# Later packing loads, a last inverse deviation on VectorE and ScalarE, and 32-column tiles for three groups of matmuls

**Profiler page.** How to read it: one execution, slowest core, us unless ns; L and a number is a source line. 1 busy time by engine, 2 the same in 40 slices (tenths; PEclk the granted TensorE clock), 3 DMA queues, 4 the chain that set the end, 5 groups by cost and what they waited for, 6 DMA issues and landing times.

```text
span 503.0 us, 8150 instructions
## 1 busy us (share of the span) xinstructions
PE 463.8 (92%) x3009; PEld 312.4 (62%) x3010; DVE 208.6 (41%) x607; ACT 140.7 (28%) x203; POOL 191.2 (38%) x336
## 2 busy tenths in 40 slices
PE   7999879989999989797947999999999999999995
PEld 3443425334443525142714889989999999899894
DVE  5877436667665646373631331131131131313211
ACT  1135344454535454437201220010010110102000
POOL 5742824465866271827474231101111111131212
PEclk9999999999999999899969999999999999999998
DMA  6998624542434252424115160060240340634000
GB/s 191 308 241 187 220 84 150 149 142 74 155 103 160 88 158 68 156 93 153 53 41 169 55 226 33 18 238 22 66 179 22 115 149 15 236 98 155 19 21 12
DMA packets 49950, 60.66 MB, mean 121 GB/s; under 512 B 4802, under 2 KB 40617, under 8 KB 49904
## 3 DMA queue, kind: packets, MB, share of 16 engines
q1 hardware_dynamic: 42224, 47.49, 31.1%
q0 software_dynamic: 3456, 7.35, 4.3%
q10 hardware_dynamic: 4224, 5.21, 3.4%
HBM read 31.79 MB, written 26.62 MB: 116 GB/s over the span
## 4 chain that ended last, share of the span: by engine, by line
PE 55%; DMA 24%; SPq 12%; issue 3%; POOL 3%; DVE 2%; ACT 1%; POOLq 0%; DVEq 0%; ACTq 0%
DMA strips<-shared 21%; PE tps L1719 11%; PE wk L1729 11%; PE tps L1739 11%; PE wk L1747 10%; SPq L438 6%; SPq L418 3%; SPq L429 3%; PE nat L1296 2%; PE wk L1350 2%; PE nat L1707 1%; PE nat L1417 1%; PE wk L1527 1%; POOL slot_rows L578 1%; PE wk L1475 1%
## 5 line engine op out<-in xcount | busy, mean ns | idle before, releaser
L669 POOL DMA_INDIRECT out_x<-attn_mem,dest x40 | 39.0, 975 | 182.6 <-DVE attn_mem L1261 179.9
L709 ACT ACTIVATE shared<-tps,mask_key 77x1024 f32<-77x1024 f32 x64 | 67.6, 1106 | 27.8 <-PE tps L1442 27.7
L941 DVE TENSOR_REDUCE rowmax<-nat 128x8 f32<-128x616 f32 x58 | 45.9, 791 | 49.2 <-PE nat L1417 49.2
L1729 PE MATMUL wk<-w_sb,shared 128*128 128x256 f32 x256 | 57.7, 379 | 0.0
L1719 PE MATMUL tps<-shared,w_sb 128*128 128x256 f32 x256 | 56.6, 379 | 0.8 <-ACT shared L812 0.8
L1739 PEld LDWEIGHTS tps<-shared,w_sb 128*128 128x128 f32 x480 | 56.0, 192 | 0.8
L1739 PE MATMUL tps<-shared,w_sb 128*128 128x128 f32 x480 | 56.0, 275 | 0.0
L1747 PE MATMUL wk<-w_sb,shared 128*128 128x256 f32 x240 | 54.3, 379 | 0.0
L1719 PEld LDWEIGHTS tps<-shared,w_sb 128*128 128x128 f32 x256 | 48.6, 190 | 7.5 <-issue 1.0
L1729 PEld LDWEIGHTS wk<-w_sb,shared 128*128 128x128 f32 x256 | 48.0, 190 | 6.2
L1417 PE MATMUL nat<-kblk,qT 64*128 64x308 f32 x232 | 46.3, 473 | 4.1 <-DVE rowmax L941 3.8
(11 more groups left out here) (195 smaller groups left out, 556.8 us busy)
## 6 DMA issues: line engine op xcount, KB each, us to landing
w_sb<-in_w SPq DMA_DIRECT2D x12, 1024.0 KB, 8.8
strips<-shared SPq DMA_DIRECT2D x28, 256.0 KB, 3.8
slot_rows<-zeros SPq DMA_DIRECT2D x1, 5340.0 KB, 30.4
x_sb<-slot_rows SPq DMA_DIRECT2D x7, 667.5 KB, 4.4
x_sb<-in_x SPq DMA_DIRECT2D x8, 512.0 KB, 8.8
w_sb<-in_w ACTq DMA_DIRECT2D x4, 1024.0 KB, 7.5
out_x<-base SPq DMA_DIRECT2D x8, 512.0 KB, 3.8
attn_mem<-strips SPq DMA_DIRECT2D x28, 128.0 KB
```

The lines of the kernel that those rows point to most:

```text
L669: pool.indirect_dma_start(out_rows, bass.IndirectOffsetOnAxis(ap=dest[n % 2][:, c:c + 1], axis=0), y_sb[n % 2][:, c, :], None, bounds_chec ...
L709: act.activation(probsT[0:SK, r % 2, 2 * i:2 * i + 2, :], tps[0:SK, 2 * i:2 * i + 2, :], ACT.Exp, bias=mask_key[:, g // GPB:g // GPB + 1]) ...
L941: dve.tensor_reduce(rowmax[:, j, :, m, :], nat_heads(g, k), AX.X, ALU.max).then_inc(rowmax_ready, 1)
L1729: last = pe.matmul(wk[(SC * n + c) % 2][:, 0:D], hidden[:, f, c * P:(c + 1) * P], w2_sb[n % 2][:, f, :], start=(f == 0), stop=(f == FC - 1))
```

**Old kernel.**

| | before |
|---|---|
| median of 3 runs | 507.38 us |
| profiled execution | 504.69 us, span 503.0 us |
| TensorE busy | 463.8 us (92%) |
| TensorE busy in 119 to 145 us (one attention group) | 25.80 of 26.00 us |
| TensorE busy in 197 to 224 us | 22.30 of 27.00 us |
| TensorE busy in 251 to 272 us (last group's tail) | 12.53 of 21.00 us |
| first transposes of the first expert start | 271.41 us |
| VectorE, ScalarE, GpSimd busy | 208.6, 140.7, 191.2 us |

**Reference program.**

```python
# B, S, D = 4, 1024, 256; 16 heads of 16; 77 keys; E = 8 experts, FF = 1024
q, k, v = split_heads(layernorm(x) @ Wq.T + bq), split_heads(ctx @ Wk.T + bk), split_heads(ctx @ Wv.T + bv)
probs = softmax(where(masked, -inf, q @ k.T / sqrt(16)))
x = x + (probs @ v) @ Wo.T + bo
t = layernorm(x).reshape(4096, 256)          # the second layernorm: 1 / sqrt(var + 1e-5)
p = softmax(t @ Wr); idx = argmax(p); pmax = max(p)
pos = position of the token among those of its expert; kept = pos < 640
y = relu(t @ W1[idx]) @ W2[idx]
x = x + where(kept, y * pmax, t)
```

**Change tried.** It has three parts. In SyncE's program the packed load of round k is issued after the gather and the store of round k + 1, and that of round 3 at the head of the next step, in front of `spread`. The inverse deviation of the last group is computed by a ScalarE square root, with a first one on other data ahead of it, then a VectorE reciprocal and a refinement of three VectorE operations, in place of GpSimd's six operations and two copies; the mean is copied by ScalarE. The matmuls of `query`, `natural_scores` and `project` are each cut into four that write 32 output partitions and use 32 columns of weights. Declarations of five semaphores are left out below.

```diff
@@ -165,7 +165,7 @@
         bn2 = sb("bn2", [P, TPG, 6])
         mv2 = sb("mv2", [P, TPG, 2])
         var1, y1, yy1, rstd1 = (sb(f"ln1_{i}", [P, TPG]) for i in range(4))
-        var2, y2, yy2, rstd2 = (sb(f"ln2_{i}", [P, TPG]) for i in range(4))
+        var2, y2, yy2, rstd2, std2 = (sb(f"ln2_{i}", [P, TPG]) for i in range(5))
 
 
         lgT = sb("lgT", [P, P])
@@ -457,6 +462,7 @@
 
             def step(m, l, a, n, c, r, o):
                 if has(r):
+                    pack_strips(r, 3)
                     spread(r)
                 if has(o) and o > 0:
                     store_base(o - 1)
@@ -464,9 +470,11 @@
                     for k in range(ROUNDS):
                         gather_sums(c, k)
                         store_strips(c, k)
-                        pack_strips(c, k)
+                        if k > 0:
+                            pack_strips(c, k - 1)
 
             pipeline(step)
+            pack_strips(LAST - 1, 3)
             spread(LAST - 1)
             store_base(LAST - 3)
             store_base(LAST - 2)
@@ -572,7 +580,11 @@
 
             def dispatch(g):
 
-                wait(pool, rstd2_step, 8 * g + 8)
+                if g < LAST:
+                    wait(pool, rstd2_step, 8 * g + 8)
+                else:
+                    pool.wait_ge(last_rstd_ready, 1)
+                    pool.wait_ge(last_mean_ready, 1)
                 wait(pool, route_ready, g + 1)
                 for j in range(TPG):
                     pool.indirect_dma_start(slots_dram, bass.IndirectOffsetOnAxis(ap=slot[g % 2][:, j:j + 1], axis=0),
@@ -648,7 +660,6 @@
             rows_kept(LAST - 2)
             second_rstd(LAST - 1)
             dispatch(LAST - 1)
-            second_rstd(LAST)
             dispatch(LAST)
             base_scales(LAST - 1)
             rows_without_expert(LAST - 1)
@@ -780,7 +791,12 @@
             copy_back(0)
             copy_attn(LAST, 3)
             copy_back(1)
+            act.activation(std2[:, 0:1], averager[:, 0:1], ACT.Sqrt).then_inc(last_std_ready, 1)
             bias_logits(LAST)
+            act.wait_ge(last_var_ready, 1)
+            act.wait_ge(last_std_ready, 1)
+            act.activation(std2[:, :], var2[:, :], ACT.Sqrt).then_inc(last_std_ready, 1)
+            act.copy(rows[LAST % 2][:, :, MEAN], mv2[:, :, 0]).then_inc(last_mean_ready, 1)
 
             def copy_tT_slots(n):
                 for k in range(KD):
@@ -1182,8 +1198,19 @@
             add_residual(LAST, 1)
             second_stats(LAST, 1)
             second_moments(LAST)
+            dve.wait_ge(moments2, NG)
+            dve.tensor_scalar(var2[:, :], mv2[:, :, 1], EPS, None, ALU.add).then_inc(last_var_ready, 1)
             masked_positions(LAST)
             place(LAST)
+            dve.wait_ge(last_std_ready, 2)
+            dve.reciprocal(y2[:, :], std2[:, :]).then_inc(last_rstd_step, 1)
+            dve.wait_ge(last_rstd_step, 1)
+            dve.tensor_tensor(yy2[:, :], var2[:, :], y2[:, :], ALU.mult).then_inc(last_rstd_step, 1)
+            dve.wait_ge(last_rstd_step, 2)
+            dve.scalar_tensor_tensor(rstd2[:, :], yy2[:, :], -0.5, y2[:, :], ALU.mult, ALU.mult).then_inc(last_rstd_step, 1)
+            dve.wait_ge(last_rstd_step, 3)
+            dve.scalar_tensor_tensor(rows[LAST % 2][:, :, RSTD], rstd2[:, :], 1.5, y2[:, :], ALU.add, ALU.mult
+                                     ).then_inc(last_rstd_ready, 1)
 
             def normalise_first_slots():
                 r = srow[0]
@@ -1347,8 +1374,9 @@
                         wait(pe, attnU_ready, ROUNDS * c)
                 bank = wk[0] if g == 0 and m == 1 else wk[1]
                 for k in range(KD):
-                    last = pe.matmul(bank[:, :], wq_sb[:, k, m * P:(m + 1) * P], xnT[g % 2][:, k, :],
-                                     start=(k == 0), stop=(k == KD - 1))
+                    for at in range(0, P, QUARTER):
+                        last = pe.matmul(bank[at:at + QUARTER, :], wq_sb[:, k, m * P + at:m * P + at + QUARTER], xnT[g % 2][:, k, :],
+                                         start=(k == 0), stop=(k == KD - 1))
                 last.then_inc(q_ps, 1)
 
             def centre_router():
@@ -1414,8 +1442,9 @@
                 for s in range(2):
                     of = slice(s * HALF, (s + 1) * HALF)
                     dst = nat_banks(g, k)[:, s, :].rearrange("p (i n) -> p i n", i=2)[:, :, 0:2 * SK]
-                    last = pe.matmul(dst, qT[g % 2][of, m, j * P:(j + 1) * P],
-                                     kblk[of, b, m, :, :].rearrange("p (i r) k -> p i (r k)", i=2), start=True, stop=True)
+                    for at in range(0, P, QUARTER):
+                        last = pe.matmul(dst[at:at + QUARTER], qT[g % 2][of, m, j * P + at:j * P + at + QUARTER],
+                                         kblk[of, b, m, :, :].rearrange("p (i r) k -> p i (r k)", i=2), start=True, stop=True)
                 last.then_inc(nat_ps, 1)
 
             def transpose_maxima(g):
@@ -1523,9 +1552,10 @@
                     wait(pe, probsT_ready, 2 * ROUNDS * NG)
                 for j in range(2):
                     for m in range(KD):
-                        at = (2 * h + j) * P
-                        last = pe.matmul(bank[:, j * D:(j + 1) * D], attnC[g % 2][:, m, at:at + P],
-                                         wo_sb[:, m, :], start=(m == 0), stop=(m == KD - 1))
+                        for at in range(0, P, QUARTER):
+                            of = (2 * h + j) * P + at
+                            last = pe.matmul(bank[at:at + QUARTER, j * D:(j + 1) * D], attnC[g % 2][:, m, of:of + QUARTER],
+                                             wo_sb[:, m, :], start=(m == 0), stop=(m == KD - 1))
                 last.then_inc(proj_ps, 1)
 
             def router_of_attn(g, l, c):
```

More of the change, by code:

```diff
@@ L304, in xattn_moe @@
         rstd2_step = sem("rstd2_step")
+        last_var_ready = sem("last_var_ready")
+        last_std_ready = sem("last_std_ready")
+        last_mean_ready = sem("last_mean_ready")
+        last_rstd_step = sem("last_rstd_step")
+        last_rstd_ready = sem("last_rstd_ready")
         averages_ps = sem("averages_ps")
```

**Effect.** The kernel now needs 3.0% less time.

The kernel after takes 491.68 us (median of 4 runs, 491.39 to 495.68), against 507.95 us before (4 runs, 505.53 to 509.28): a ratio of 0.970, 95% interval 0.964 to 0.977.

A forecast was written before the change was run, and what follows sets the result against it. It took TensorE to run the experts' half without gaps and the attention groups nearly so. From 507.4 us it took 5 for packing, 1 for last deviation and 1 for tiles, giving 500.4; predicted 500.5 us, range 494 to 506.5.

The forecast's parts named there:

- The forecast's path: Attention groups: last gather issued only at 173.32 us, ScalarE waits 2.61 us for sums, TensorE 8.9 us in all for exponentials.
- TensorE is nearly gapless there, so little of that reaches it: Attention groups: TensorE has almost no gaps, so little of ScalarE's lateness reaches it beyond 8.9 us of waits for exponentials.
- only 5 us for the packing: Attention groups: later packing lets the gather go about 2 us sooner and removes most of these waits, minus 5 us.
- The last inverse deviation: Tail before the experts: rows go out some 3.5 us sooner, but unread matmuls hold TensorE to 269.64 us; minus 1 us.
- the unread matmuls move about 1 us later: Tail: new VectorE operations sit before the tile counts that start these matmuls, moving them about 1 us later.
- Column tiles: Scores, queries, projections: four tiles cost about one wide matmul, smaller first weight load; minus 1 us, give or take 5.
- the 26 us that the forecast feared: Natural scores: row halves stop overlapping, a call takes 1.2 us not 0.79, adding some 26 us; slower had chance 0.10.

**Why the forecast was right in direction and wrong in size.**

**The main cause.** SyncE issues, for each of four rounds of a group, a small gather of softmax sums, a store of the strip to DRAM and a packed load of that strip, which waits until the strip has landed. Before, each gather stood behind the landing of the round before it: SyncE spent 103.3 us in 28 waits for strips, 3.7 us each. Four of these (14.8 us), eight spreading loads of 0.65 us (5.2 us), and twelve issues of about 0.5 us (6 us) make 26 us, as long as a group of attention takes once these stops are gone (25.4 us on average). So SyncE was a second bottleneck beside TensorE, with no room for one slow transfer. With the packed loads a round later it waits 28.1 us in all for strips, and the gather of the last round, up to 3.9 us late before, goes out on time. That change alone made the kernel 14 us faster (494.98 us, ratio 0.972). Moving a single packed load of each group behind the last gather gave 9 us (500.08 us, ratio 0.982).

**The forecast's path, late gather, ScalarE waits for the sums, TensorE for its exponentials: right, but incomplete as a cause.** With ScalarE waiting for its own round's sums alone the kernel got no faster (512.87 us, ratio 1.001): TensorE then waited for the normalised attention, which hangs on the same late gather through the reciprocal and on the spreading loads. The forecast named the wait that ended last, and the fix worked because it went to SyncE, where both paths start.

**The step that failed: "TensorE is nearly gapless there, so little of that reaches it", and so only 5 us for the packing.** It was measured at 14 us. Three things were missed.

First, the stretches taken for typical were good ones. TensorE's busy time, granted clock, DMA share and GB/s before, in the stretch of the forecast's timeline, in the last of the six groups and in all six:

```profile
150.00:182.00 32.00, 30.68 (x227) 1.00 0.35 113
195.51:223.84 28.33, 23.63 (x166) 0.94 0.39 124
59.57:223.84 164.27, 150.69 (x1095) 0.98 0.40 127
```

and all six with the packing alone:

```profile
59.91:212.38 152.47, 147.05 (x1095) 1.00 0.42 138
```

So TensorE was idle for 13.6 us in the six groups before and for 5.4 us with the packing alone: 8.2 us less. The profile before also had the stretch of 197 to 224 us, with 4.7 us idle of 27. The waits for the exponentials alone fell by 7.3 us, from 8.9 to 1.6, already more than the 5 us forecast. The group of 119 to 145 us, where TensorE was busy 25.80 of 26.00 us, took 25.63 us before and takes no less with the packing alone; the others took 26.2 to 29.5 us and went to 25.1 to 25.8. The chain of work that ended last had a landing of strips or SyncE's issues in nearly every piece from 38 to 200 us, and 36% of the span for DMA and SyncE: a sign that SyncE had no slack.

Second, the granted clock, the share of its full speed that TensorE was given, fell behind two of these stops. One of them, and TensorE around it (the same columns):

```profile
72.18 1.07 PE L1475 MATMUL wk<-shared,v_ones 77*32 77x512 f32 x8 [2.54 <-ACT shared L709]
```

```profile
69.60:72.20 2.60, 0.06 (x5) 1.00 0.10 28
72.20:74.00 1.80, 1.80 (x16) 0.87 0.42 131
74.00:76.00 2.00, 2.00 (x12) 0.50 0.44 130
76.00:78.00 2.00, 2.00 (x14) 0.76 0.50 171
```

0.50 is 1.2 GHz and 1.00 is 2.4 GHz. TensorE counts as busy there, so its busy share hides the loss. The profile before has two such half-clock stretches of 3.4 us in the attention groups, each worth 1.7 us, and the profiles with the packing changed have none there. The 8.2 us of idle time and these 3.4 us make 11.6 of the 11.8 us by which the groups got shorter.

Third, one profile is one execution. The profiled one took 504.69 us, less than every one of the 36 that were timed (505.53 to 514.05). The profiled executions before and with the packing alone differ by 9.4 us (504.69 to 495.27): the 11.8 us of the groups, less 0.7 us at their start and in the tail and 1.7 us of slow clock at the start of the experts. The medians differ by 14.6 us. The old order passes every late landing on: with the deviation alone changed one execution lost 8.46 us in a single stop, with the tiles alone one lost 5.12 us. Such stops seem to be the other 5 us of the median; this was not isolated.

**The last inverse deviation, where the rows go out 3.5 us sooner but the unread matmuls hold TensorE, so minus 1 us: the mechanism was right, the size seems too small.** Counted from the last transpose of the row maxima, the loads of the sent rows are issued 3.8 us sooner in the kernel after (40.0 against 43.9 us), and the first transposes of the experts, which now start right behind the unread matmuls, 1.2 us sooner. The forecast had the unread matmuls move about 1 us later; counted in the same way they end 0.3 us later with this part alone. Alone the part measured 2.4 us (507.38 us, ratio 0.995 with 0.991 to 1.000, which does not exclude 1 us), and on top of the packing 3.6 us. With the packing alone TensorE stood 2.48 us in front of the transposes and the clock fell behind it:

```profile
260.30 0.66 PE L1690 MATMUL nat<-ident,shared 128*128 128x128 f32 x4 [2.48 <-DVE shared L1197]
```

A stretch of its first expert matmuls (busy us and records of PE, PEld, DVE, ACT and POOL, then granted clock, DMA share, GB/s):

```profile
262.00:264.00 2.00, 2.00 (x6) 1.55 (x5) 0.00 (x0) 0.01 (x1) 0.00 (x0) 0.54 0.99 351
```

The first 32 records of expert matmuls took 8.83 us there, against 7.14 us in the kernel before. With the packing and the last deviation both changed they take 7.14 us again, and the clock is full:

```profile
262.00:264.00 2.00, 2.00 (x11) 1.76 (x10) 0.28 (x1) 0.60 (x1) 0.21 (x1) 1.00 0.10 34
```

Between these two profiled executions the experts start 1.7 us sooner (258.62 against 260.30) and lose no 1.7 us to the slow clock, which makes the 3.4 us by which they differ (495.27 to 491.86).

**Column tiles, which cost about what a wide matmul costs, minus 1 us, give or take 5: the cost was read rightly, and the 1 us did not come.** Nor did the 26 us that the forecast feared from a call of natural scores of 1.2 us; a call takes 0.75 us. Alone the tiles measured 510.85 us (ratio 1.002), and with packing and deviation changed the kernel takes 491.40 us without them and 491.68 us with them. The costs by form, in the kernel without tiles but with all else changed:

```profile
L1444 PE MATMUL nat<-kblk,qT 64*128 64x308 f32 x232 | 45.7, 467 | 3.8 <-DVE rowmax L957 3.6
```

and in the kernel after:

```profile
L1446 PE MATMUL nat<-kblk,qT 64*32 64x308 f32 x928 | 43.5, 430 | 5.9 <-DVE rowmax L957 5.2
```

TensorE is 2.2 us less busy with natural scores, and waits 1.6 us more for VectorE, which reduces them to row maxima. The mean weight load of natural scores fell from 187 ns (64 x 128) to 105 ns (64 x 32). The Trainium skill, "TensorE: Matmul & The Clock Gate", section "LDWEIGHTS (loading the stationary operand)", says that a load's time goes with its columns; the trace agrees in direction, not in proportion. The Trainium skill, the same page, section "Part 3: Packing small matmuls — row/col tiling" describes tiles as a way to fill an array that lies partly idle; these matmuls already used all 128 columns, and the runs show no gain from cutting them.

**What to carry to other kernels.**

Add up one period of a queue's program, issues and blocking waits for landings included, and hold it against the period of the busiest engine: a queue that is as long is a second bottleneck, even where the engine looks 99% busy in one stretch. Put a load that waits for a store behind whatever else is ready in that queue, the step that starts the longest path first of all. Read several periods and not one, and count with a stop of TensorE the slow clock that may follow it, since that loss is booked as busy time.

**What the runs showed of the hardware.**

Stops of nearly the same length had different sequels in one execution of the kernel before: behind 2.54 and 2.70 us of waiting the granted clock fell to half for 3.4 us (0.50 from 74 to 76 and from 208 to 210 us), behind 2.57 us it did not (1.00 from 102 to 106 us). The weighing of values behind the last two took 1.92 us at the slow clock and 1.06 us at the full one:

```profile
206.60 1.92 PE L1475 MATMUL wk<-shared,v_ones 77*32 77x512 f32 x8 [2.70 <-ACT shared L709]
...
101.92 1.06 PE L1475 MATMUL wk<-shared,v_ones 77*32 77x512 f32 x8 [2.57 <-ACT shared L709]
```

The two row halves of natural scores kept their overlap when each was cut into four column tiles: sixteen records take 0.75 us where four took 0.79. The table load for ScalarE's square root took 1.28 us and was hidden by its early place; the logits' bias behind it came about 0.7 us later than it could, ended at 237.74 us, and the transposes that need it started at 238.32 us, right behind other matmuls. A second load of 1.28 us follows at the start of the experts, at 259.95 us, since ScalarE needs its exponential again there; TensorE's matmuls, started at 260.08 us, ran on beside it.
